# A constant row added to the output by accumulating DMAs in the third layer instead of by VectorE in the dense part

**Trace summary.** How to read it: one execution, slowest core, us unless ns; L and a number is a source line. 1 busy time by engine, 2 the same in 40 slices (tenths; PEclk the granted TensorE clock), 3 DMA queues, 4 the chain that set the end, 5 groups by cost and what they waited for, 6 DMA issues and landing times. The chain is left out here.

```text
span 3163.6 us, 42259 instructions
## 1 busy us (share of the span) xinstructions
PE 1831.1 (58%) x9549; PEld 1387.9 (44%) x9549; DVE 2308.6 (73%) x8951; ACT 1891.0 (60%) x5902; POOL 2094.2 (66%) x1971
## 2 busy tenths in 40 slices
PE   0111999996766355656665666574466664445443
PEld 0001666766666344444544454323356553222221
DVE  6642888886666389999999999858688885433332
ACT  0001999997666367777777777683377774222221
POOL 5767777776888876666666666730455544777777
PEclk9999999999898778888888778795688887555556
DMA  6344999985666477776666666418544442332322
GB/s 239 100 93 158 301 302 301 251 238 105 91 92 89 50 188 215 209 222 207 209 210 216 218 205 213 148 39 287 159 121 118 121 118 83 88 87 83 87 82 66
DMA packets 380358, 506.84 MB, mean 160 GB/s; under 512 B 66597, under 2 KB 195419, under 8 KB 380110
## 3 DMA queue, kind: packets, MB, share of 16 engines
q1 hardware_dynamic: 295438, 401.86, 40.8%
q0 software_dynamic: 84672, 102.29, 16.5%
HBM read 259.57 MB, written 245.95 MB: 160 GB/s over the span
## 5 line engine op out<-in xcount | busy, mean ns | idle before, releaser
L1135 POOL DMA_INDIRECT rows_ab<-state,src_row_t x392 | 393.5, 1004 | 411.5 <-SPq L1071 142.7
L866 PE MATMUL bank<-m1w,feat_a 128*128 128x128 f32 x1568 | 279.8, 337 | 158.7 <-DVE feat_b L775 103.7
L866 PEld LDWEIGHTS bank<-m1w,feat_a 128*128 128x128 f32 x1568 | 265.5, 250 | 224.0 <-issue 147.7
L711 POOL DMA_INDIRECT state<-rows_ab,end_t x196 | 304.4, 1553 | 72.0 <-issue 53.0
L893 POOL DMA_INDIRECT rows_o<-state,src_t x196 | 197.1, 1006 | 177.6 <-ACT nb_h L282 130.2
L243 DVE BATCH_NORM_STATS2 ne_stat<-rows_ab 128x6 f32<-128x128 f32 x392 | 85.2, 280 | 308.3 <-DMA rows_ab<-state,src_row_t 307.9
L282 ACT ACTIVATE na_h<-xin,nd_small 128x128 f32<-128x128 f32 x528 | 251.9, 767 | 0.5 <-DVE nd_small L275 0.5
L636 POOL DMA_INDIRECT src_row_t<-row_of,src_t x196 | 208.6, 1064 | 59.7 <-issue 59.7
L266 ACT ACTIVATE ne_small<-ne_small,eps_col 128x4 f32<-128x4 f32 (+1 forms) x147 | 43.4, 295 | 342.3 <-DVE ne_small L261 342.3
L903 POOL DMA_INDIRECT rows_o<-state,dst_t x196 | 204.2, 1042 | 59.7 <-issue 53.3
L627 POOL DMA_INDIRECT row_of<-end_rows,end_t x196 | 197.8, 1009 | 65.3 <-issue 65.3
(11 more groups left out here) (242 smaller groups left out, 6686.5 us busy)
## 6 DMA issues: line engine op xcount, KB each, us to landing
state<-rows_o SPq DMA_DIRECT2D x244, 260.0 KB, 3.9
state<-xin SPq DMA_DIRECT2D x195, 256.0 KB
out_x<-feat_cd SPq DMA_DIRECT2D x195, 256.0 KB
rows_ab<-state SPq DMA_DIRECT2D x131, 260.0 KB
xin<-in_x SPq DMA_DIRECT2D x131, 256.0 KB
mask<-mask_line SPq DMA_DIRECT2D x196, 128.0 KB, 3.4
xin<-state SPq DMA_DIRECT2D x98, 256.0 KB, 2.6
xin<-state SPq DMA_DIRECT2D x64, 260.0 KB
```

What stands on the lines that cost most here:

```text
L711: pool.indirect_dma_start(out=state, out_offset=index_of(end_t[:, 0, :], c, g), in_=messages[c % 4][:, g, :], in_offset=None, compute_op=A ...
L866: last = nc.tensor.matmul(banks[2 + b % 2][0:n, g * P:(g + 1) * P], feat_a[:, b % 2, g * P:g * P + n], W["m1w"][:, :], start=True, stop=True)
L1135: pool.indirect_dma_start(out=rows_ab[:, s, g, 0:width], out_offset=None, in_=source, in_offset=index_of(src_row_t[:, :], c, g), bounds_ch ...
```

**Starting point.**

| | us |
|---|---|
| median of 3 runs | 3171.41 |
| lowest, highest | 3168.24, 3171.53 |
| profiled execution, its own time | 3165.36 |
| its span in the trace | 3163.6 |
| VectorE (DVE) busy | 2308.6 (73%) |
| GpSimd (POOL) busy | 2094.2 (66%) |
| ScalarE (ACT) busy | 1891.0 (60%) |
| TensorE (PE) busy | 1831.1 (58%) |

**Reference program.**

```python
h = relu(layernorm(x)); x = x + L0(h, src, dst, W, b)          # max over neighbours
h = relu(layernorm(x)); x = x + L1(h, src, dst, ...)           # edge MLP with batch norms, summed by dst
h = relu(layernorm(x)); x = x + L2(h, norm, src, dst, W1, W2)  # messages, leaky relu, unit length
h = relu(layernorm(x)); x = x + L3(h, src, dst, edge_weight, W1, b1, W2, b2)

def L3(x, src, dst, edge_weights, W1, b1, W2, b2):
    coef = rsqrt(deg[src] * deg[dst]) * edge_weights
    agg = segment_sum(x[src] * coef[:, None], dst)
    h = relu(agg @ W1 + b1)
    return h @ W2 + b2
```

**Patch.** The dense part no longer adds the constant row: it stores `x3` from the same slots to both `state3` and the output. VectorE copies the constant row four times into `wide`, 2048 columns of `rows_ab[:, 4:8]`, at the start of `layer1b`. During the edge part of the third layer GpSimd issues, four steps after each gather of a chunk, one direct DMA that adds `wide` to 2048 columns by up to 128 partitions of the output in memory, 49 in all for 51.2 MB. The fourth layer waits for them before its gathers.

```diff
@@ dense2_sync
             def store_out(t):
                 for b in (2 * t, 2 * t + 1):
                     n = parts_of(b)
-                    wait(sp, d2_ready, b + 1)
-                    sp.dma_start(out_blocks[b * P:b * P + n, :], final[0:n, b % 2, :]).then_inc(dense_out[b % 4], 16)
+                    wait(sp, d2_x3, b + 1)
+                    sp.dma_start(out_blocks[b * P:b * P + n, :], x3_slots[b % 4][0:n]).then_inc(dense_out[b % 4], 16)
...
-        final = feat_cd
+        wide = rows_ab[:, 4:8].rearrange("p i g d -> p (i g d)")[:, 0:4 * ROW]
+        out_wide = out.rearrange("(a g) d -> a (g d)", g=4 * G)
+        WIDE_BLOCKS = -(-N // (4 * ROW))
+        assert N % (4 * G) == 0 and WIDE_BLOCKS <= CHUNKS
+
+        def add_constant(pool, c):
+
+            if c == 0:
+                pool.wait_ge(wide_made, 1)
+                for s in range(4):
+                    pool.wait_ge(dense_out[s], 48 * len(range(s, BLOCKS, 4)))
+            n = min(P, N // (4 * G) - c * P)
+            if c < WIDE_BLOCKS:
+                pool.dma_start(out_wide[c * P:c * P + n, :], wide[0:n, :], accum_op=ALU.add).then_inc(constant_added, 16)
@@ dense2_vector
-            def final_x(b):
-                n = parts_of(b)
-                wait(v, d2_x3, b + 1)
-                if b >= 2:
-                    v.wait_ge(dense_out[(b - 2) % 4], 16 * len(range((b - 2) % 4, BLOCKS, 4)) + 32 * ((b - 2) // 4 + 1))
-                v.tensor_tensor(final[0:n, b % 2, :], x3_slots[b % 4][0:n], banks[7][0:n, :], ALU.add).then_inc(d2_ready.sem, 1)
-
...
-                      + slow + [(3, lambda t: new_x(2 * t)), (3, lambda t: new_x(2 * t + 1)),
-                                (3, lambda t: final_x(2 * t)), (3, lambda t: final_x(2 * t + 1))], CHUNKS)
+                      + slow + [(3, lambda t: new_x(2 * t)), (3, lambda t: new_x(2 * t + 1))], CHUNKS)
@@ layer2_pool
-            run_steps(CHUNKS, [(0, gather_of(pool, rmax, state, XW, l2_in, l2_rows_s))])
+            run_steps(CHUNKS, [(0, gather_of(pool, rmax, state, XW, l2_in, l2_rows_s)), (4, lambda c: add_constant(pool, c))])
@@ layer3_pool
             pool.wait_ge(ends3_stored, 1)
+            pool.wait_ge(constant_added, 16 * WIDE_BLOCKS)
             run_steps(CHUNKS, [(0, gather_of(pool, rmax, state3, P, l3_in, l3_rows_s)), (8, scatter)])
@@ the block of VectorE, before layer1b_vector
+            for i in range(4):
+                last = v.tensor_copy(wide[:, i * ROW:(i + 1) * ROW], banks[7][:, :])
+            last.then_inc(wide_made, 1)
```

More of the change, by code:

```diff
@@ L302, in build_gnn @@
         (scanned0, d2_x3, scanned1, scanned2, scanned3) = in_turn("scanned0_and_later", CHUNKS, BLOCKS, CHUNKS, CHUNKS, CHUNKS)
-        (d2_ready, l2_prod, l3_coef) = in_turn("d2_ready_and_later", BLOCKS, CHUNKS, CHUNKS)
+        (l2_prod, l3_coef) = in_turn("l2_prod_and_later", CHUNKS, CHUNKS)
         (d2_chain, l2_chain, l3_act) = in_turn("d2_chain_and_later", PAIRS, CHUNKS, CHUNKS)
@@ L359, in build_gnn @@
         spare_out = sem("spare_out")
+        wide_made, constant_added = sem("wide_made"), sem("constant_added")
         bias_ready, bias_in = sem("bias_ready"), sem("bias_in")
```

**After the run.** Run time went down by 1.5%.

The kernel takes 3120.78 us (median of 4 runs, 3116.73 to 3125.78) where the kernel before takes 3170.11: 49 us less, a ratio of 0.985 with a 95% interval of 0.9828 to 0.9871. The profiled execution took 3125.78 us, with a span of 3124.0 against 3163.6, so the two traces show 39.6 us of the gain.

The account below looks back on a forecast made before the run. The prediction took VectorE as the dense part's limit, with GpSimd close behind, and the additions as fitting the third layer's free DMA time: 3171 - 118 + 3 + 12 = 3068 us, between 3038 and 3180 us.

Parts of the forecast that it names:

- both large terms of the sum: 118 us returned in the dense part, and 12 us charged in the third layer for collisions with gathers and masks.
- The return of the dense part: Dense part: the removed addition, 0.680 us a block over 196 blocks, gives at most 133 us; 118 us taken as returned.
- 15 us off for GpSimd: Dense part: of at most 133 us only 118 taken as returned, as GpSimd could not go below some 377 in 450.
- the runner-up: Dense part: GpSimd, issuing three groups of indirect transfers, 300.7 us busy in 450, with only 68.9 and 3.7 us of waits.
- the 86% that the forecast gave VectorE: Dense part: the share of time VectorE was said to need without the addition, about 86%.
- the 84% that it gave GpSimd: Dense part: GpSimd's claimed floor, some 377 us in 450, or 84%.
- The cost in the third layer's edge part: Third layer: 51.2 MB of accumulating transfers fit in 192 us of free DMA time; 12 us charged for collisions.
- half of the plain rate: Third layer: additions also read their target, so they take 306 us and stretch the layer by 114.
- the plain rate, 334 GB/s: Third layer: additions at the dense part's rate take 153 us and fit; held nearer since each piece is 8 KB.
- the copies that build the wide row: VectorE: four copies costing under 3 us, entered in the sum as 3 us.
- The strongest way to the other side: Third layer: at 88 GB/s additions take 583 us, layer grows some 391, kernel about 3444 us; slower overall given 0.17.

Follow-up runs that it names:

- e1s: Not a run: a buffer name in the profile line of TensorE's product L1000 in the changed kernel, read with feat_ends; that instruction is recorded at 2.04 us.

**Why the prediction was wrong.**

The change made the kernel 49 us faster (3170.1 to 3120.8 us); 3068 us had been forecast, 102 less than before, in a range of 3038 to 3180 us. The direction and the range held. The size did not: both large terms of the sum were missed, by about the same amount and in the same direction, one by 32 us and the other by 31. The main cause of the measured outcome is this: the dense part gave back only 85.6 us, as VectorE then had to wait for ScalarE, and the additions in memory took about 42 us of that away again, as they filled the DMA engines of the edge part.

**The return of the dense part was forecast at 118 us and was 85.6.** The forecast priced the addition by its busy time, 196 times 0.680 or 133 us, and took 15 us off for GpSimd. Two things were wrong in it.

First, the busy time of an instruction is more than VectorE gets back without it. Its recorded instructions overlap: before the change the two additions of a pair began at 1606.69 us, and the next instruction began at 1607.88, though the two are recorded as 1.27 us long.

```profile
1606.69 1.27 DVE L804 TENSOR_TENSOR feat_cd<-xin,bank 128x512 f32<-128x512 f32 x2
1607.88 1.63 DVE L243 BATCH_NORM_STATS2 nd_stat<-rows_ab 128x6 f32<-128x128 f32 x8
```

That is 1.19 us a pair, and 98 pairs make 117 us, not 133. Over the whole dense part the time in which VectorE was busy at all fell by 114.0 us, from 894.4 to 780.5.

Second, the next limit was looked for at the wrong engine. The forecast read that ScalarE was busy 152.68 of 200 us, took it for free, and named GpSimd as the runner-up. But ScalarE goes through a fixed list of steps, and about once a chunk it stands still for 3.1 us until TensorE, which first works off the two 512-column products of the edge chunk, has the product that ScalarE's scaled copy needs. One such round of the changed kernel, TensorE and then ScalarE, from the timeline (start and length in us; in brackets the idle time before):

```profile
1599.67 2.04 PE L1000 MATMUL bank<-feat_ends,e1s 128*128 128x512 f32 x2 [4.42 <-issue]
1601.51 1.91 PE L1001 MATMUL bank<-feat_ends,e1d 128*128 128x512 f32 x2
1603.22 1.70 PE L872 MATMUL bank<-m1w,feat_a 128*128 128x128 f32 x8
```

```profile
1601.57 0.33 ACT L266 ACTIVATE nd_small<-nd_small,eps_col 128x8 f32<-128x8 f32 x1
1604.95 0.60 ACT L835 ACTIVATE feat_b<-bank 128x512 f32<-128x512 f32 x1 [3.06 <-PE bank L872]
```

With that wait ScalarE's round is longer than VectorE's without the addition: in 450 us ScalarE was busy 369.0 and waited 82.7 for TensorE, which leaves nothing, where VectorE was busy 429.7. ScalarE's square root, the last of its steps, comes late, and VectorE waits for it: 17.3 us in the 450, and 34.9 over the dense part, where it had been 3.3. In all VectorE was idle 28.4 us longer (12.6 before, 40.9 after), and 114.0 less 28.4 is the measured 85.6.

That ScalarE sets the pace was shown by two kernels. With ScalarE's scaled copy cut to a quarter of its columns, the wait of VectorE went from 17.3 to 0.4 us in 450 and the dense part from 821.4 to 790.8 us, which is 116 under the 907.0 before the change, about all that the addition had taken. With a third of GpSimd's transfers taken out of its second half, the dense part stayed at 821.2, so nothing in the runs answers to the 15 us taken off for GpSimd. What the wait for TensorE alone costs was not tried; its part is read from the waits. It stood in the trace before the change: 341.3 us busy and 75.4 waiting for TensorE are 93% of 450, more than the 86% that the forecast gave VectorE without the addition and the 84% that it gave GpSimd.

**The cost in the third layer's edge part was forecast at 12 us and was about 42.** Without the 49 additions the kernel took 3078.6 us (median of 4 executions, 3066.5 to 3087.8), 42.2 less than with them and 91 less than before; in the traces the stage grew by 42.7 us, from 401.3 to 444.0. The forecast saw that the DMA engines were half busy there (0.48) and that the additions would fill the room at half of the plain rate, but chose the plain rate, 334 GB/s, because the pieces are long. That is the term that failed. Length goes with cheaper adding, but not with the price of a plain write: 88 GB/s in the scatters of 520-byte rows, 162 at 4 KB a row and 212 at 8 KB, against 367 for plain writes of 8 KB rows. An addition of 1 MB cost 4.94 us of all 16 engines and a plain write of the same megabyte 2.86, a factor of 1.73. A chunk took 7.55 us before and its own transfers needed 3.8 us of the engines; with an addition in each chunk they need 8.7. So with the additions the share stood at 1.02 in the middle of the stage, a chunk took 8.33 us, 0.78 more, which makes 38 us in 49 chunks, and the stage was 427 to 444 us long in the three traces that held all additions.

That it is not the number of transfers, GpSimd's 1.02 us to issue one, or the megabyte as such, was shown by two more kernels. With half the columns in each of the 49 additions the stage took 408.3 us, and with all 51.2 MB written without adding 403.9 us. In those a chunk needs 7.0 and 6.6 us of the engines, under its 7.55, and the DMA share over the stage stayed at 0.83 and 0.78. Each was executed once. The writes are clear of the spread, but the half additions do not exclude a cost that grows evenly with the bytes: traces with all additions differ by 17 us, and the one with none had 387.2 us. Whether the added time of a packet passes in the DMA engine or in the memory behind it, these runs do not tell.

The Trainium skill, "DMA: Bandwidth & Descriptors", section "Queues, rings and completion order", says that each DMA engine takes turns between its queues a packet at a time. The trace does not show single turns, and so neither bears this out nor speaks against it. It shows that the additions in q0 held up the transfers of the other queue: its mask loads landed 8.7 us after their issue, and 3.0 before the change and in the kernel without the additions, and VectorE's statistics waited for loads of node rows up to 5.3 us, where they had waited 0.3 at most for any transfer:

```profile
DVE ne_stat L243 <- DMA rows_ab<-state,src_row_t: 16.2, 12, 2.2
DVE ne_stat L243 <- DMA xin<-state: 14.3, 3, 5.3
```

**What held.** VectorE was the limit of the dense part before the change, the copies that build the wide row (four of 0.68 us) did not show (from the last new state to the first gather it is 199.6 us before and 198.7 after), and the two stages account for the gain nearly as a sum: 85.6 back less 42.7 spent is 42.9, and the span gained 39.6. The strongest way to the other side, the 88 GB/s of the first layer's accumulating scatters of 520-byte rows, was far too dear for 8 KB pieces, which went at 212 GB/s; the truth lay between half of the plain rate, 167 GB/s, and the plain rate, 334, and the sum had no term for that middle. That the time lies within the range is owed to its width.

**What stays open.** The same additions stretched the stage by 26, 33 and 43 us over the 401.3 of before, in three profiled executions of kernels that differ only ahead of the stage. Which part of that is chance was not tried, and without additions a second trace had 387.2 us, so the 401.3 is itself one execution.

**What to carry to other kernels.**

When an engine that is 99% busy is relieved, the gain is the start-to-start time of the removed instructions (here 1.19 us a pair, where the two are recorded at 0.68 each), cut by the engine that comes next; and the next one is found by adding an engine's forced waits (here ScalarE's 3.1 us a chunk for TensorE) to its busy time, not by its busy share alone. Work moved to the DMA engines is priced in engine time, round by round: take the share of one round, count an accumulating transfer at well over a plain one (here 1.73 times), and compare the sum with the length of the round. Here it was 8.7 us in a round of 7.55 where the stage grew by 43 us, and 7.0 and 6.6 where it grew by 7 and 3.

**What the runs showed of the hardware.**

- Per time of all 16 engines, with the gathers in the same queue taken off at 0.304 us each, an accumulating DMA from SBUF into memory with 8 KB per partition row moved 212 GB/s of added data (4.94 us for 1 MB), with 4 KB per row 162 GB/s (3.24 us for half a megabyte), and accumulating scatters of 520-byte rows 88 GB/s. Plain writes of 8 KB rows moved 367 GB/s (2.86 us).
- One of these DMAs kept GpSimd busy for a median of 1.02 us when it adds, with 8 KB or 4 KB a row, and for 0.58 us when it only writes.
- TensorE's granted clock was 0.81 over the edge part before the change. In one execution without the additions it stood at 1.00, the 2.4 GHz level, for 100 us, in which TensorE did 468 products (417 in 100 us before the change), and the stage was 14 us shorter. In the 50 us ahead of the rise the clock was 0.64 and TensorE busy 19.8 us; in the kernel with the additions these were 0.62 and 17.4, and the clock then was 0.80. What let it rise was not tried.
- Two 128 by 512 VectorE additions recorded at 0.68 us each took 1.19 us together from start to start.
